# An eight-core gated cross-attention and local-attention block: one DMA queue, smaller parts and more warm-up matmuls in the opening

### What does this kernel compute?

```python
# _L0_xattn_ref: latents = layernorm(x), media = ctx_1024, 8 sequences of 64 + 64 tokens per core
xn = layer_norm(media, g_media, b_media);  ln = layer_norm(latents, g_latent, b_latent)
q = (ln @ Wq) heads * scale                      # 16 heads of 64, DIM = 128
k, v = split(concat([xn, ln], axis=1) @ Wkv)     # 128 keys per sequence
alphas = softmax(where(mask, -max, q @ k^T))
cross = (alphas @ v) @ Wout + bout
x = x + tanh(g_xattn) * cross
# _L0_ffn_ref: two layers on layernorm(x)
for l in range(2):
    q, k, v = split(shift_token(x) @ wqkv[l])    # 8 heads; l2norm, rotary, causal local attention
    x = x + local_attention(q, k, v) @ wo[l]
    h = layernorm(shift_token(x)) @ w1[l] + b1;  a, g = split(h)
    x = x + (a * gelu(g)) @ w2[l] + b2
out = x_cross + tanh(g_ffn) * x
```

### What was edited?

- All loads but pack1 and the mask go on SyncE's queue: the first half of the tokens, Wq and Wk of two head blocks, of the next two, the second half of the tokens, and then the other four head blocks.
- The statistics of the two pairs that are loaded together are taken in one pass of four tiles, with one power on GpSimd in place of two.
- A group of `qk_products` is now two head blocks on both halves of the array's rows, alternating, into two neighbouring banks, in place of four head blocks on one half. Two groups (before: three) come ahead of the first queries; the layout of `Ah` and `Al` follows.
- 21, 2 and 3 warm-up matmuls, in place of 13 and 3; the two transposes come one after the other.
- `TURN` and `BANK` are new as a whole: the same pieces of work in another order and in other banks.

```diff
-WARM_UP = 13
+WARM_UP = (21, 2, 3)
 TURN = {                      # every row is new; two of them:
-    "scores": [265, 282, 299, 407, 433, 464, 481, 533, 622, 688, 842, 869, 927, 951, 1077, 1174],
+    "scores": [259, 276, 303, 355, 433, 458, 475, 648, 665, 736, 814, 889, 977, 994, 1019, 1103],
-    "mlp_residual": [1915, 1957, 2087, 2109, 2664, 2670, 2739, 2750],
+    "mlp_residual": [1899, 1910, 2035, 2045, 2644, 2649, 2718, 2730],
@@ sync
+            load_tokens(0)
+            load_query_weights(0, slice(0, 2))
+            load_query_weights(1, slice(2, 4))
+            load_tokens(1)
+            load_query_weights(2, slice(4, 8))
@@ tensor
             def qk_products(k):
-                g = A_ORDER[k]
-                pe.wait_ge(s_wq[k // 2], 16)
-                pe.wait_ge(s_wk[k // 2], 16)
-                r = slice(64 * (g // 2), 64 * (g // 2) + 64)
-                for i in range(4):
-                    hb = 4 * (g % 2) + i
-                    last = nc.tensor.matmul(bank[A_GROUP_BANK[g]][:, i * P:(i + 1) * P], WqT[r, hb, :], WkT[r, hb, :],
-                                            start=True, stop=True)
+                pe.wait_ge(s_wq[min(k, 2)], 16)
+                pe.wait_ge(s_wk[min(k, 2)], 16)
+                wait(pe, s_av, k - 1)
+                two = banks[:, QK_BANKS[k % 2], :]
+                for hb in (2 * k, 2 * k + 1):
+                    c = slice(hb % 2 * P, (hb % 2 + 1) * P)
+                    for e in range(2):
+                        r = slice(64 * e, 64 * e + 64)
+                        last = nc.tensor.matmul(two[:, e, c], WqT[r, hb, :], WkT[r, hb, :], start=True, stop=True)
@@ tensor, opening
-            warm_up(WARM_UP)
-            for k in range(2):
-                qk_products(k)
-                keys_transposed(k, k, bank[FIRST_KEYS_BANK[k]])
-            qk_products(2)
-            warm_up(3)
+            warm_up(WARM_UP[0])
+            qk_products(0)
+            warm_up(WARM_UP[1])
+            for t in range(2):
+                keys_transposed(t, t, bank[FIRST_KEYS_BANK[t]])
+            qk_products(1)
+            warm_up(WARM_UP[2])
             for q in range(4):
                 first_queries(q)
@@ scalar
             act.dma_start(p1[:, :], pack1).then_inc(s_p1, 16)
-            act.dma_start(WqT[:, 0:HPB // 2, :], wqT[:, 0:HPB // 2, :]).then_inc(s_wq[0], 16)
-            act.dma_start(WkT[:, 0:HPB // 2, :], wkT[:, 0:HPB // 2, :]).then_inc(s_wk[0], 16)
@@ vector
-            def row_stats(t, par):
-                dve.bn_stats(ST[:, par, 0, :], XC[:, 2 * t, :])
-                dve.bn_stats(ST[:, par, 1, :], XC[:, 2 * t + 1, :]).then_inc(s_st, 1)
+            def row_stats(s):
+                for b in range(4):
+                    last = dve.bn_stats(ST[:, b, :], XC[:, 4 * s + b, :])
+                last.then_inc(s_st, 1)
@@ gpsimd
-                pool.tensor_tensor(R1[:, par, :], V1[:, par, :], mhb[:, 0:2], ALU.pow).then_inc(s_r1, 1)
+                pool.tensor_tensor(R1[:, :], V1[:, :], mhb[:, 0:4], ALU.pow).then_inc(s_r1, 1)
```

More of the change, by code:

```diff
@@ L45 @@
 TURN = {
[L46 to L50, removed]
-    "scores": [265, 282, 299, 407, 433, 464, 481, 533, 622, 688, 842, 869, 927, 951, 1077, 1174],
[L52 to L142, removed]
-    "mlp_residual": [1915, 1957, 2087, 2109, 2664, 2670, 2739, 2750],
+    "row_stats": [214],
+    "wv_high": [234, 266],
+    "qk_product": [None, None, 238, 247],
+    "wv_low": [246, 360],
+    "qk_high": [None, None, 253, 261],
+    "scores": [259, 276, 303, 355, 433, 458, 475, 648, 665, 736, 814, 889, 977, 994, 1019, 1103],
@@ new lines @@
+    "qk_low": [None, None, 263, 348],
+    "maxima": [281, 298, 360, 378, 484, 511, 544, 670, 713, 758, 846, 911, 1000, 1030, 1094, 1127],
+    "bias_gated": [292],
+    "cross_values": [293, 321, 384, 393, 515, 564, 610, 694, 842, 926, 1036, 1075, 1122, 1152, 1205, 1293],
+    "exps": [293, 320, 372, 447, 513, 540, 601, 683, 747, 773, 891, 950, 1012, 1042, 1106, 1147],
+    "layer_tables": [298],
+    "cross_values_out": [309, 338, 474, 521, 532, 631, 680, 856, 896, 945, 1082, 1105, 1165, 1190, 1261,
+        1314],
@@ new lines @@
+    "row_rstd": [330],
+    "queries": [None, None, None, None, 331, 344, 373, 405, 525, 545, 574, 620, 682, 753, 802, 831],
+    "add_bias": [343, 582, 1221, 1228],
+    "queries_out": [None, None, None, None, 349, 399, 407, 423, 566, 575, 593, 639, 734, 800, 917, 934],
+    "weights_high": [350, 563, 572, 1098, 1110, 1235, 1447, 1659],
+    "reciprocals": [359, 407, 473, 494, 542, 569, 630, 712, 844, 866, 955, 1040, 1045, 1092, 1200, 1230],
+    "probs_normalised": [381, 411, 477, 499, 546, 589, 647, 716, 848, 870, 959, 1044, 1060, 1167, 1204,
+        1244],
@@ new lines @@
+    "normalised": [None, None, 388, 408],
+    "probs_transposed": [418, 450, 538, 557, 633, 641, 703, 795, 881, 937, 1011, 1084, 1143, 1196, 1255,
+        1320],
+    "keys_transposed": [None, None, 425, 429],
+    "probsT_out": [430, 463, 554, 570, 646, 691, 816, 834, 921, 1020, 1115, 1154, 1180, 1220, 1281, 1338],
+    "keysT_out": [None, None, 434, 473],
+    "keysT_low": [None, None, 443, 496],
+    "cross_mixed": [495, 504, 590, 599, 716, 725, 857, 870, 1055, 1064, 1166, 1175, 1227, 1236, 1348, 1357],
@@ new lines @@
+    "cross_mixed_out": [508, 583, 627, 647, 729, 742, 870, 883, 1069, 1133, 1180, 1211, 1241, 1250, 1404,
+        1408],
+    "weights_low": [605, 626, 664, 1119, 1146, 1836, 1868, 1910],
+    "cross_out": [764, 947, 1263, 1421],
+    "cross_added": [800, 983, 1299, 1457],
+    "x1_rstds": [819, 1001, 1317, 1475],
+    "x1_normalised": [830, 1041, 1333, 1486],
+    "shifted": [866, 1051, 1344, 1493, 1908, 1916, 2042, 2050],
+    "hT_high": [888, 1073, 1357, 1505, 1918, 1925, 2053, 2120],
+    "hT_low": [893, 1079, 1368, 1510, 1923, 1935, 2087, 2185],
@@ new lines @@
+    "k_product": [906, 1094, 1368, 1512, 1925, 1982, 2084, 2187],
+    "q_product": [915, 1187, 1377, 1530, 1934, 2002, 2112, 2196],
+    "k_squares": [926, 1185, 1384, 1529, 1941, 2037, 2101, 2275],
+    "q_squares": [942, 1203, 1396, 1547, 1953, 2045, 2147, 2227],
+    "q_rotary": [956, 1232, 1434, 1584, 2016, 2092, 2207, 2240],
+    "causal": [977],
+    "q_rotated": [978, 1261, 1514, 1605, 2037, 2113, 2250, 2290],
+    "q_summed": [1010, 1251, 1424, 1559, 1981, 2058, 2175, 2277],
+    "k_rotary": [1047, 1201, 1405, 1541, 1952, 2068, 2128, 2297],
@@ new lines @@
+    "k_summed": [1066, 1271, 1395, 1569, 1971, 2048, 2156, 2287],
+    "k_rotated": [1077, 1281, 1427, 1562, 1974, 2089, 2151, 2318],
+    "norms_clipped": [1104, 1291, 1453, 1582, 2014, 2090, 2188, 2318],
+    "value_product": [1131, 1389, 1540, 1630, 1991, 2057, 2160, 2233],
+    "norms_inverse": [1137, 1295, 1473, 1598, 2027, 2110, 2195, 2321],
+    "newton": [1149, 1371, 1490, 1615, 2039, 2123, 2226, 2334],
+    "keys_scaled": [1184, 1380, 1498, 1626, 2058, 2134, 2234, 2341],
+    "values_out": [1193, 1465, 1585, 1678, 2057, 2074, 2310, 2407],
@@ new lines @@
+    "values_placed": [1204, 1476, 1596, 1689, 2068, 2088, 2322, 2418],
+    "k_transposed": [1215, 1400, 1521, 1648, 2076, 2152, 2266, 2360],
+    "kT_out": [1229, 1439, 1564, 1670, 2091, 2165, 2295, 2373],
+    "q_transposed": [1248, 1409, 1551, 1639, 2067, 2139, 2274, 2350],
+    "qT_out": [1260, 1430, 1577, 1661, 2082, 2155, 2287, 2364],
+    "score_product": [1302, 1328, 1455, 1479, 1583, 1607, 1671, 1702, 2094, 2122, 2169, 2208, 2304, 2328,
+        2375, 2394],
+    "maxima_f": [1324, 1348, 1473, 1495, 1602, 1623, 1693, 1720, 2114, 2147, 2190, 2231, 2322, 2344, 2396,
+        2433],
@@ new lines @@
+    "exps_f": [1335, 1360, 1483, 1508, 1614, 1635, 1705, 1731, 2125, 2174, 2205, 2244, 2336, 2381, 2415,
+        2447],
+    "exps_summed": [1359, 1383, 1514, 1532, 1638, 1659, 1745, 1755, 2166, 2198, 2259, 2268, 2360, 2405,
+        2442, 2470],
+    "probs_normalised_f": [1370, 1397, 1535, 1544, 1649, 1671, 1757, 1767, 2177, 2210, 2271, 2281, 2372,
+        2417, 2453, 2482],
+    "probs_transposed_f": [1417, 1451, 1560, 1564, 1691, 1717, 1778, 1782, 2225, 2229, 2296, 2300, 2428,
+        2432, 2493, 2497],
@@ new lines @@
+    "probsT_out_f": [1426, 1460, 1572, 1593, 1700, 1727, 1787, 1792, 2235, 2239, 2306, 2332, 2437, 2442,
+        2503, 2507],
+    "values_mixed": [1468, 1501, 1597, 1619, 1732, 1740, 1796, 1804, 2247, 2256, 2318, 2340, 2446, 2454,
+        2511, 2519],
+    "outT_out": [1555, 1559, 1609, 1657, 1753, 1757, 1809, 1817, 2265, 2270, 2358, 2402, 2468, 2473, 2524,
+        2532],
+    "out_product": [1568, 1656, 1760, 1849, 2281, 2409, 2475, 2531],
+    "residual": [1611, 1716, 1780, 1869, 2339, 2429, 2496, 2552],
@@ new lines @@
+    "mlp_shifted": [1695, 1722, 1786, 1875, 2367, 2436, 2501, 2561],
+    "stats": [1707, 1735, 1814, 1886, 2379, 2451, 2513, 2572],
+    "rstd": [1719, 1747, 1826, 1900, 2391, 2463, 2525, 2585],
+    "normed": [1730, 1764, 1837, 1914, 2414, 2479, 2537, 2607],
+    "mlp_transposed": [1750, 1775, 1864, 1923, 2464, 2490, 2547, 2614],
```

(140 more changed lines are left out.)

### Where does the old version spend its time?

One profiled execution on the slowest core, in us unless ns is written; L12 is line 12 of the kernel. 1 busy time (PEld: TensorE's weight loads), 2 busy tenths in 40 slices (PEclk: granted clock), 3 DMA queues, 4 the chain that ended last, 5 costly groups with the idle time before them and its releaser, 6 DMA issues.

```text
span 176.2 us, 4729 instructions; the slowest of 8 cores (174.0 to 176.2 us)
## 1 busy us (share of the span) xinstructions
PE 163.4 (93%) x1680; PEld 138.6 (79%) x1680; DVE 122.4 (70%) x357; ACT 120.7 (69%) x373; POOL 94.3 (54%) x119
## 2 busy tenths in 40 slices
PE   7549999999999999999989999989999999999773
PEld 2137899999989989888978888878788678789673
DVE  0059337978284566899989888654899999676651
ACT  3314265776964784374658899869698899994981
POOL 1026412626745089739577386588255788454700
PEclk9965579999999999999999999999999999999997
DMA  4997006800000070000000101100001000110011
GB/s 85 227 251 234 3 0 186 271 26 4 0 0 4 0 242 2 0 6 0 4 2 15 34 15 33 32 4 0 4 2 43 16 4 0 35 30 4 2 33 30
DMA packets 11117, 8.28 MB, mean 47 GB/s; under 512 B 4779, under 2 KB 9686, under 8 KB 11094
## 3 DMA queue, kind: packets, MB, share of 16 engines
q1 hardware_dynamic: 10660, 7.38, 15.3%
q10 hardware_dynamic: 434, 0.59, 1.9%
HBM read 6.66 MB, written 0.26 MB: 39 GB/s over the span
## 4 chain that ended last, share of the span: by engine, by line
PE 80%; DVE 6%; DMA 5%; issue 3%; ACT 2%; POOL 1%; SPq 0%; DVEq 0%; ACTq 0%; POOLq 0%
PE bank L633 10%; PE bank L564 8%; PE bank L537 8%; PE bank L587 6%; DMA XC<-in_x 5%; PE bank L598 5%; PE bank L681 5%; PE bank L721 5%; PE bank L577 4%; PE bank L746 4%; PE bank L710 4%; PE bank L612 3%; PE bank L494 3%; PE bank L773 3%; PE bank L694 2%
## 5 line engine op out<-in xcount | busy, mean ns | idle before, releaser
L1357 POOL TENSOR_TENSOR Pr<-Pr,rc 128x512 f32<-128x512 f32 x16 | 16.7, 1042 | 19.5 <-DVE rc L1064 19.4
L1373 POOL TENSOR_TENSOR qr<-rab 128x512 f32<-128x512 f32 x16 | 20.4, 1285 | 11.7 <-DVE rab L1111 11.7
L871 ACT ACTIVATE Pr<-bank,mx 128x128 f32<-128x128 f32 x64 | 22.6, 377 | 2.0 <-DVE mx L1059 2.0
L954 ACT ACTIVATE Pf<-bank,fb,rn 128x64 f32<-128x64 f32 x64 | 20.7, 416 | 1.3 <-DVE fb L1168 1.2
L1111 DVE TENSOR_TENSOR rab<-bank,RT 128x1024 f32<-128x1024 f32 x16 | 19.2, 1218 | 0.2 <-ACT sq L933 0.2
L564 PE MATMUL bank<-KT,QP 128*128 128x128 f32 x128 | 17.0, 277 | 0.0
L860 ACT ACTIVATE QP<-bank 128x512 f32<-128x512 f32 x16 | 9.6, 601 | 10.3 <-PE bank L537 9.9
L564 PEld LDWEIGHTS bank<-KT,QP 128*128 128x128 f32 x128 | 15.9, 191 | 0.6
L1069 DVE COPY PT<-bank 128x512 f32<-128x512 f32 x16 | 10.9, 683 | 5.3 <-PE bank L577 4.2
L1367 POOL TENSOR_TENSOR Pf<-Pf,fr 128x256 f32<-128x256 f32 x16 | 9.8, 616 | 8.4 <-DVE fr L1175 8.2
L1074 DVE COPY VC<-bank 128x512 f32<-128x512 f32 x16 | 10.8, 679 | 4.6 <-PE bank L587 3.9
(11 more groups left out here) (147 smaller groups left out, 516.2 us busy)
## 6 DMA issues: line engine op xcount, KB each, us to landing
W<-in_wqkv SPq DMA_DIRECT2D x2, 768.0 KB, 5.9
VX<-V SPq DMA_DIRECT2D x16, 64.0 KB, 2.1
W<-in_w SPq DMA_DIRECT2D x2, 341.0 KB, 7.4
pack<-in_pack SPq DMA_DIRECT2D x1, 552.0 KB, 9.3
Wv<-in_wv SPq DMA_DIRECT2D x2, 256.0 KB, 6.4
Wout<-in_wout SPq DMA_DIRECT2D x1, 512.0 KB, 8.3
Wo<-in_wo SPq DMA_DIRECT2D x2, 256.0 KB
XC<-in_ctx SPq DMA_DIRECT2D x2, 128.0 KB, 5.9
```

Of the source, the lines that this page charges most:

```text
L871: last = act.activation(Pr[:, u4, i, :], sv[:, i, :], ACT.Exp, bias=mx[:, u4, i:i + 1], accum_out=sm[:, u4, i:i + 1])
L954: last = act.activation(Pf[:, j % 2, c, e, :], bank[BANK["s"][i]][:, c * SEQ:(c + 1) * SEQ], ACT.Exp, bias=fb[:, j % 2, n:n + 1], scale=rn ...
L1357: pool.tensor_tensor(Pr[:, n % 4, :, :], Pr[:, n % 4, :, :], rc[:, n % 4, :, None].to_broadcast([P, 4, KEYS]), ALU.mult).then_inc(s_pn, 1)
L1373: return pool.tensor_tensor(qr[:, j % 2, w, :, :].rearrange("p h (s d) -> p h s d", s=2), cos, sin, ALU.add)
```

### What were the times without the change?

| | |
|---|---|
| median of 3 runs | 177.27 us (176.86 to 178.34) |
| profiled execution | 177.98 us |
| its span, slowest core (core 1) | 176.2 us (cores 174.0 to 176.2) |
| TensorE busy, share of the span | 163.4 us, 93% |
| VectorE, ScalarE, GpSimd | 70%, 69%, 54% |
| TensorE idle from 24 to 80 us | 0 us |

### What happened to the run time?

The kernel now needs 4.1% less time.

The changed kernel takes 170.06 us (median of 4 runs, 169.86 to 170.20) beside 177.06 us for the kernel before. The ratio is 0.959 with a 95% interval of 0.9541 to 0.9639, so by the medians 7.0 us are gone. The profiled execution took 170.18 us; its slowest core is now core 3, with a span of 168.3 us.

The account below looks back on a forecast made before the run. The prediction took the opening to be bound by token arrival, then by TensorE at its lower clock. It summed the opening to minus 7 us, took off 0.3 us for waits, priced the new order at zero: 170.3 us, range 167.6 to 173.6.

Parts of the forecast that it names:

- Tokens first: Load of x at the opening: the first half of the tokens, alone at the head, lands near 6.8 us, 3.9 us earlier.
- that tokens and warm-ups are what makes the opening short: Opening: early tokens and 21 warm-ups that raise the clock let the first queries end near 16 us, 8.5 us earlier.
- The clock: TensorE in the opening: 21 warm-ups at about 0.43 us each reach 10 us; the clock rises there and stays up.
- The first queries: The 24 matmuls ending the opening: start near 13 us instead of 20.1, take about 2.7 us instead of 4.6.
- One more group behind them: Behind the first queries: one more group of weight products, costing 1.1 us at the full clock.
- Given back: Behind the opening: 0.3 us taken off for ScalarE and VectorE waits that appear when TensorE stops hiding them.
- The new order: Everything behind the opening: its new order priced at zero, within 1.5 us either way.
- The total: Whole kernel: 170.3 us predicted, range 167.6 to 173.6 us, chance 0.94 of faster by over 1%.

### Why the forecast of 170.3 us held, and which of its steps did not

**The main cause.** The first scores, the first work behind the opening, start about 8 us earlier (23.5 to 25.7 us on the eight cores before, 15.6 to 17.8 us after). The rest of the kernel, 150.4 to 150.7 us before and 150.5 to 152.0 us after, passes on all but 0.1 to 1.6 us of that. Two causes act together, tokens at the head of one queue and an opening in which TensorE's line holds no group of products that waits for late weights; with both, the clock stays at 2.4 GHz on seven cores of eight, where it had fallen to 1.2 GHz on all. The new loads alone gave 0.9902 of the time before. The loads with 21 warm-ups gave 0.9854. With the third group of weight products moved behind the first queries as well it was 0.9699. The whole new opening with the old issue order behind it gave 0.9603 (170.13 us), and the full change 0.9590. Without the new loads the changed kernel falls back to 0.9899 (175.11 us).

**Tokens first.** The forecast was that the first tokens land near 6.8 us instead of 10.7. The statistics, which wait for them, start at 5.1 to 6.2 us on the eight cores, so they land about a microsecond sooner than forecast. But 10.7 us was the latest core before; there the statistics started at 6.9 to 10.8 us, and core by core they come 1.7 to 5.2 us earlier, so the 3.9 us is about the middle. The Trainium skill, "DMA: Bandwidth & Descriptors", section "Queues, rings and completion order", says that each DMA engine takes turns between the queues it has work for. The trace agrees: before, with weights on ScalarE's queue, SyncE's queue had moved 0.30 MB by 7 us on the profiled core; after, with weights behind the tokens, 0.92 MB.

**The step that failed: that tokens and warm-ups are what makes the opening short.** These two alone bring 2.5 us (174.84 us measured), not 7. The forecast took the three groups of products ahead of the queries as plain work, and priced the regrouping only as one group moved behind them, at a cost of 1.1 us. It did not ask what a group ahead of them waits for. On a core that kept its full clock (core 5), with loads and warm-ups but the old groups, the third group waited until 12.39 us for the last part of WkT, and the first queries, which don't read its result, stood behind it until 13.92 us; in the changed kernel core 5 starts them at 11.19 us. On the slowest core of that run the wait was 2.15 us, the clock fell in it, and the group took 2.05 us instead of 1.13. Moving this one group gave 1.55% of the kernel before, about 2.7 us, or 1.4 us by the medians, which come from two chips. Most of it came through the clock: with the move six cores kept it and not two, while a core that kept it either way ended only about a microsecond earlier (168.2 to 169.6 us, beside 169.1 and 169.6).

**The clock.** The forecast had 21 warm-ups reach 10 us at 0.43 us each. They did not: they sped up at 3.6 us on the slowest core and at 6.6 us on another, and on the slowest core all 21 were done by 7.0 us, with idle stretches behind them that the clock survived on seven cores of eight. So the clock did stay up, but not because the warm-ups filled the gap: with 13 of them the kernel took 171.28 us (0.9642 beside 0.9590, intervals that overlap) and four cores of eight still kept the clock; and 21 in the old opening gave nothing that can be measured (0.9977, interval to 1.0003). The eight extra warm-ups are worth about a microsecond, and in the profile that microsecond was lost behind the opening: the slowest core started its first scores no later than that of the changed kernel (17.83 and 17.81 us), and its clock then read 0.85 from 22 to 30 us and 0.83 from 30 to 40.

**The first queries** were to start near 13 us and end near 16. They start at 11.2 to 12.7 us, and on the slowest core end at 16.8. On core 5 their 24 matmuls run from 11.19 to 14.5 us: 3.3 us, not the 2.7 that was forecast: they start 0.12 us apart, with one stop of about 0.2 us after the first twelve.

**One more group behind them** was priced at 1.1 us and costs nothing. Two groups now take 1.09 us together (16 instructions), as much as one took before. Which part of the regrouping does this is open: with the two row halves one after the other instead of in alternation a group took 0.72 us as well, and the kernel 169.77 us, so the alternation itself is not the cause.

**Given back.** 0.3 us was taken off for new waits. It is 0.1 to 1.6 us by core, 0.6 on average, and 0.1 on the core that came last. TensorE's idle time from 24 to 50 us went from 0 to 2.05 us on core 0, one of the first to reach it, where GpSimd had other work ahead of the first normalised probabilities. It was 0.62 us on the core that came last. Cores that finish the opening 2 us apart end 0.6 us apart (167.7 and 168.3 us).

**The new order** was priced at zero, within 1.5 us. With the old order and banks the new opening took 170.13 us, so this term was right.

**The total** came out within 0.3 us, and part of that is luck. The forecast's own terms, 8.5 us earlier less 1.1 for the extra group, give 7.4 us, and it went on with 7; 7 less the 0.3 us that it took off, from 177.27 us, is 170.6 us and not 170.3. Its terms missed in both directions: on the slowest cores of the two profiles the opening gained 7.9 us, and on most other cores some of the gain was given back. And the two parts it rested on, tokens and warm-ups, bring only 2.5 us without the regrouping that it had priced as a cost.

### What carries over to other kernels?

For each engine that executes in order, ask of every item in its opening what it waits for and whether the next items need its result. An item that waits for the last load holds up all that is ready behind it, and here it cost 1.4 to 2.7 us although its own work took 1.1, most of that through the clock that fell while it waited. Loads, order and clock are one problem: each of the two parts tried alone gave at most 1%, all together 4.1%, so a single part that is tried alone and found small is not shown to be useless. And where every core must keep its clock, count the cores that do: the time is that of the slowest.

When the opening of a kernel gets shorter, look at the next loads and at the engines that prepare their data. Here they kept their old times and took back up to 1.6 us of the gain on the cores that came first.
